# LSTM recurrence on one core: the products of the masked inputs split by columns around the recurrent products, and the order of the products ahead of the loop changed

**Trace summary.** The page is one execution under the profiler, slowest core; times in us unless marked ns, Lnnn a source line. Parts: engine busy times, 40 slices in busy tenths (PEclk is TensorE's granted clock), DMA queues, the critical chain, the costliest instruction groups (busy, mean ns, idle before and its releaser), DMA issues. The chain is left out here.

```text
span 2248.8 us, 47611 instructions
## 1 busy us (share of the span) xinstructions
PE 2037.0 (91%) x20176; PEld 1362.3 (61%) x20176; DVE 1388.5 (62%) x2276; ACT 1117.6 (50%) x2032; POOL 407.2 (18%) x328
## 2 busy tenths in 40 slices
PE   6758857999799999876889999999999999999997
PEld 1122326878643333443667777777777777777776
DVE  6869764444345555456566666666675766666665
ACT  0046122232245555322656666666666666666665
POOL 0000042211100000002422212222221312212211
PEclk9989878999989999998899999999999999999998
DMA  9900022221040000001200010100101010010000
GB/s 385 420 11 0 23 71 77 78 78 41 10 157 0 0 0 0 17 10 46 87 35 1 23 39 23 38 24 1 38 24 38 23 39 1 24 39 1 1 1 10
DMA packets 24807, 108.68 MB, mean 48 GB/s; under 512 B 2729, under 2 KB 12105, under 8 KB 16825
## 3 DMA queue, kind: packets, MB, share of 16 engines
q1 hardware_dynamic: 24642, 106.25, 13.0%
HBM read 88.90 MB, written 0.56 MB: 40 GB/s over the span
## 5 line engine op out<-in xcount | busy, mean ns | idle before, releaser
L2760 PE MATMUL gh_psH<-gh_w,gh_zT 128*128 128x256 f32 x2048 | 488.6, 384 | 0.7 <-DVE g_hacc L2704 0.7
L2760 PEld LDWEIGHTS gh_psH<-gh_w,gh_zT 128*128 128x128 f32 x2048 | 376.2, 190 | 82.7 <-issue 38.4
L2559 POOL TENSOR_TENSOR gh_p<-gh_p,gh_tot 128x800 f32<-128x800 f32 x128 | 192.4, 1524 | 814.7 <-DVE gh_tot L2688 814.7
L2597 ACT ACTIVATE gh_sq<-gh_zT 128x2048 f32<-128x2048 f32 x64 | 237.6, 3712 | 2.5 <-DVE gh_dred L2639 2.5
L2729 PE MATMUL gh_psR<-g_xT,gh_qkv 128*128 128x256 f32 x960 | 225.7, 388 | 0.0
L2729 PEld LDWEIGHTS gh_psR<-g_xT,gh_qkv 128*128 128x128 f32 x960 | 170.0, 189 | 48.6 <-ACT gh_qT L2577 13.5
L2628 ACT ACTIVATE gh_pT<-gh_psR 100x512 f32<-100x512 f32 x256 | 139.1, 594 | 97.0 <-PE gh_psR L2769 97.0
L2577 ACT ACTIVATE gh_qT<-gh_psR 128x512 f32<-128x512 f32 x240 | 143.6, 598 | 75.9 <-PE gh_psR L2729 75.9
L2618 ACT ACTIVATE gh_zT<-gh_psS 128x512 f32<-128x512 f32 x128 | 72.7, 594 | 181.4 <-PE gh_psS L2833 181.4
L2686 DVE TENSOR_REDUCE gh_tot<-gh_p 128x16 f32<-128x1600 f32 x64 | 116.4, 1819 | 71.9 <-ACT gh_p L2611 71.9
L2675 DVE TENSOR_REDUCE gh_top<-gh_psS 128x16 f32<-128x1600 f32 x64 | 116.8, 1825 | 67.9 <-PE gh_psS L2791 66.9
(11 more groups left out here) (492 smaller groups left out, 3298.3 us busy)
## 6 DMA issues: line engine op xcount, KB each, us to landing
gene_ring<-in_genes SPq DMA_DIRECT2D x39, 1120.0 KB, 11.9
gh_w<-in_g_w SPq DMA_DIRECT2D x8, 2048.0 KB
delta_y_rolled<-delta_y SPq DMA_DIRECT2D x32, 448.0 KB
gh_qkv<-in_g_qkv SPq DMA_DIRECT2D x8, 1224.5 KB, 5.4
lstm_maskB<-lstm_mask_rows SPq DMA_DIRECT2D x4, 1024.0 KB, 13.6
lstm_w<-in_lstm SPq DMA_DIRECT2D x1, 2560.0 KB
lstm_w<-in_lstm SPq DMA_DIRECT2D x1, 2048.0 KB, 7.6
delta_w<-in_delta SPq DMA_DIRECT2D x1, 1408.0 KB, 7.4
```

Of the source, the lines that this page charges most:

```text
L2559: nc.gpsimd.tensor_tensor(PR[:, spans, :, :], PR[:, spans, :, :], tot[:, spans, :].unsqueeze(3).broadcast_to([P, SPANS // 2, 4, LATENT]), ...
L2597: a(SQ[:, :, :].rearrange("p n h -> p h n"), zT[:, t.v % 2, :, :, :].rearrange("p h r t -> p h (r t)"), ACT.Square).then_inc(s["sq"], 1)
L2760: ins = mm(psH[:, 0:FF2], zT[:, t.v % 2, h, :, :].rearrange("p r t -> p (r t)"), W1[:, t.out_group % 2, h, :], start=h == 0, stop=h == GHE ...
```

**Timings so far.**

| | before |
|---|---|
| median of 3 runs | 2254.44 us (2249.39 to 2256.73) |
| the profiled execution's own time | 2250.42 us |
| its span | 2248.8 us |
| TensorE busy over the span | 2037.0 us (91%) |
| stretch 700 to 800 us (inside the loop): TensorE, VectorE, ScalarE busy | 99.58, 58.60, 58.32 us |
| granted TensorE clock, 700 to 800 us | 1.00 |
| granted TensorE clock, 600 to 640 us | 0.69 |
| `hT` of the second group, starts of first and last copy | 656.3 and 928.5 us, 63 copies |

**Reference program.**

```python
mask = (top_idx.T[:, None, :] == jnp.arange(E)[None, :, None]).astype(x.dtype)
expert_x = (mask[..., None] * flat_x[None, None]).reshape(K, E, S_, B_, I_)
...
def step(carry, xt):
    h, c = carry
    gates = xt @ Wi + h @ Wh + b
    i_, f_, g_, o_ = jnp.split(gates, 4, axis=-1)
    c = jax.nn.sigmoid(f_) * c + jax.nn.sigmoid(i_) * jnp.tanh(g_)
    h = jax.nn.sigmoid(o_) * jnp.tanh(c)
    return ((h, c), h @ Wo + bo)
...
y = jnp.einsum('ken,nk,keno->no', mask, rw, out)
```

**Patch.** In the loop, `inputs` takes a range of columns. Columns 0 to 255 are done where all 512 were, and columns 256 to 511 follow behind `recur`. The second call doesn't start a new sum. Ahead of the loop, `lessen(4, MOE)` moves from behind the bias products to ahead of the coefficient sums. VectorE's addition of the bias part goes behind the first masked inputs, and TensorE's wait for it behind the first input products.

```diff
 # VectorE
             v.tensor_copy(coefR[:, :, :], psH[:, 0, 0:GROUPS * STEPS]...).then_inc(s["coefR"], 1)
-            dve.wait_ge(s["bothps"], 2)
-            v.tensor_tensor(c.H[:, :, :], c.H[:, :, :], psP[:, :, :]..., ALU.add).then_inc(s["bo"], 1)
...
             for step in range(2):
                 for g in range(GROUPS):
                     masked_inputs(step, step, g)
+            dve.wait_ge(s["bothps"], 2)
+            v.tensor_tensor(c.H[:, :, :], c.H[:, :, :], psP[:, :, :]..., ALU.add).then_inc(s["bo"], 1)
 # TensorE
             ins.then_inc(s["bothps"], 1)
+            lessen(4, MOE)
...
             ins.then_inc(s["bothps"], 1)
-            lessen(4, MOE)
             pe.wait_ge(s["less"], MOE)
-            pe.wait_ge(s["bo"], 1)
             pe.wait_ge(s["zero"], 3)

-            def inputs(parity, g):
+            def inputs(parity, g, lo, hi):
                 bank = 2 * parity + g
                 for j in range(MEMBERS):
                     e = g * MEMBERS + j
-                    mm(psG[j * TRACK_ROWS:(j + 1) * TRACK_ROWS, bank, :],
+                    mm(psG[j * TRACK_ROWS:(j + 1) * TRACK_ROWS, bank, lo:hi],
                        xm[:, parity, e * PICKS:(e + 1) * PICKS, :].rearrange("p k b -> p (k b)"),
-                       WI[:, e * GATES:(e + 1) * GATES], start=True, stop=False)
+                       WI[:, e * GATES + lo:e * GATES + hi], start=lo == 0, stop=False)
...
                     if more(t):
                         pe.wait_ge(xm_made[g], t + 3)
                         pe.wait_ge(gates_read[g], t + 1)
-                        inputs(parity, g)
+                        inputs(parity, g, 0, GATES // 2)
                     if not last:
                         pe.wait_ge(h_T[g], t + 1)
                         recur(1 - parity, g)
+                    if more(t):
+                        inputs(parity, g, GATES // 2, GATES)
...
-                    inputs(t, g)
+                    inputs(t, g, 0, GATES)
                     if t == 0:
                         recur(t, g)
+            pe.wait_ge(s["bo"], 1)
             steps(pe, body)
```

More of the change, by code:

```diff
@@ L1509, in _ @@
                           ).then_inc(s["coefR"], 1)
-            dve.wait_ge(s["bothps"], 2)
-            v.tensor_tensor(c.H[:, :, :], c.H[:, :, :], psP[:, :, :].rearrange("p a (i d) -> p (a i) d", d=P),
-                            ALU.add).then_inc(s["bo"], 1)
             dve.wait_ge(s["zero"], 3)
@@ L1542, in _ @@
                     masked_inputs(step, step, g)
+            dve.wait_ge(s["bothps"], 2)
+            v.tensor_tensor(c.H[:, :, :], c.H[:, :, :], psP[:, :, :].rearrange("p a (i d) -> p (a i) d", d=P),
+                            ALU.add).then_inc(s["bo"], 1)
             def rest():
```

**Predicted.** The prediction took TensorE's in-order issue to bound the loop at 4.24 us a step. From 2254.4 us it took 9.3 us for the loop and 2 us for the work ahead: 2243 us, range 2236 to 2251.

**After the run.** Change in run time: -0.52%.

| | before | after |
|---|---|---|
| median of 8 runs each | 2250.52 us (2248.58 to 2256.73) | 2240.18 us (2234.98 to 2244.48) |
| ratio to before | 1 | 0.9948, 95% interval 0.9931 to 0.9965 |
| span of the profiled execution | 2248.8 us | 2235.9 us |
| one step of the loop | 4.390 us | 4.224 us |
| instructions in the span | 47611 | 49595 |

The kernel became 0.52% faster. The median of before over 8 runs is 3.9 us lower than that of the 3 runs on which the forecast was made. On 2250.5 us the interval stands for 7.9 to 15.5 us. The time of a step is taken from the copies of the second group's turned hidden state: (928.5 - 656.3) / 62 = 4.390 us before and (914.0 - 652.1) / 62 = 4.224 us after.

What follows compares the result with a forecast made beforehand.

Steps and rivals of the forecast that it cites:

- The step of the loop: In the loop: a step of 4.24 us in place of 4.39 us, 0.15 us less, 9.3 us in all.
- the new limit: In the loop: TensorE bounds a step at 2 x (0.84 + 0.85 + 0.43) = 4.24 us.
- The first term: In each half step of the loop: 0.84 us from turning to recurrence.
- the second: In each half step of the loop: 0.85 us of recurrence on TensorE.
- A group's own ring: In the loop, each group's cycle: hidden rows, turning on TensorE, recurrent products, gates, hidden rows; a step took 4.39 us.
- the 0.29 us: In the loop before the change: recurrence stood 0.29 us past the hidden state's finished copy, behind input products not needed yet.
- turning, copy and hand-overs: In the loop, ahead of the recurrence: turning 0.42 us, copy 0.30 us, hand-overs about 0.12 us, 0.84 us in all.
- the least that the prediction gave for TensorE's work in a step: In the loop: 2 x (0.38 + 0.85 + 0.85) = 4.16 us, so at most 0.23 us a step, 14 us, to gain.
- The doubled instructions: In the loop: twice the instructions and weight loads of the input products, assumed to hide in the pipeline.
- the strongest way to a slower kernel: In the loop: 0.15 us more per split set, a step of 4.54 us, kernel about 2262 us; chance of slower 0.07.
- The work ahead of the loop: Ahead of the loop: changed weights made earlier gain 0.69 us for certain, at most 2.96 us; 2 us taken.
- the bound: Ahead of the loop: at most 2.96 us to gain, down to the masked inputs being ready at 645.24.

**Why the prediction was right.**

The prediction was 2243 us, with a range of 2236 to 2251 and faster as the likely case. The measured median is 2240.18 us, 0.52% under before (ratio 0.9948, interval 0.9931 to 0.9965). The forecast was a gain of 11.3 us on a median of 2254.4 us; measured were 10.3 us on 2250.52 us.

**The main cause.** The kernel became faster because half of each group's masked-input products, 256 of 512 columns, no longer stands on TensorE between the turning of the hidden rows and the recurrent products. Before, the recurrence started 1.23 us after the turning, because 0.85 us of input products had to be issued first; after, 0.80 us. A step went from 4.390 to 4.224 us, 0.166 us less, which over 62 steps is 10.3 us. With this split alone, and the old order ahead of the loop, the step took 4.223 us and the kernel 0.9953 of before (0.9938 to 0.9967). With the products cut in the same halves but both issued ahead of the recurrence, the step took 4.363 us and the kernel 0.9993 (0.9977 to 1.0009). The place of the second half makes 0.14 us of the 0.166 us, the cut at most 0.03 us.

**The step of the loop.** The prediction took TensorE, which executes in order, as the new limit: 0.84 us from turning to recurrence, 0.85 us of recurrence and 0.43 us of the second half, so 4.24 us a step. The trace has 0.80, 0.88 and 0.43 us and a step of 4.224 us. The first term was 0.04 us too large and the second 0.03 us too small, so they nearly cancel. It said 9.3 us for the loop; the difference between first and last sigmoid is 10.3 us. Its claim that each second half makes the other group's turning wait is seen too: the hidden rows are ready at 780.19 us and turned at 780.51 us, 0.32 us later, against 0.06 us before. A group's own ring shows the whole trade. Turning to recurrence fell from 1.23 to 0.80 us, the way from the recurrence over the gates to the hidden rows stayed (3.10 and 3.11 us), and the wait for the turning rose from 0.06 to 0.32 us: 4.39 us became 4.23 us.

One reading was of one group only. The prediction saw the recurrence 0.29 us behind its copy, held up by input products alone. In the other group the copy itself ended just 0.05 us ahead of the recurrence, as it stood behind ScalarE's work on the gates, so there copy and input products held it up together. The forecast didn't rest on the 0.29 us: it took turning, copy and hand-overs anew, and in the changed kernel both copies start 0.47 us after their turnings.

The Trainium skill, "TensorE: Matmul & The Clock Gate", section "Step-by-step: what each phase is for", says that matmuls "stay in program order" and that only weight loads are pulled ahead. The trace agrees in this place: the turning's weight loads start at 780.30 us, 0.21 us ahead of its products, and the turning itself doesn't pass the input products issued from 780.08 us on.

**How far it can go.** With all 512 columns behind the recurrence the step took 5.29 us and the kernel 2306.0 us. TensorE then stands idle for 0.37 us in each half step, waiting for the copy, and afterwards issues 0.86 us of input products ahead of the other group's turning. With 384 columns ahead and 128 behind, the step took 4.161 us, the kernel 0.992 of before (0.9904 to 0.9937). There a group's own ring closes without a wait: 0.98 us from turning to recurrence, and 3.18 us from the recurrence (781.52) over sigmoid, cell and hidden rows to its next turning (784.70) make 4.16 us, and TensorE's stream makes 2 x (0.98 + 0.88 + 0.22) = 4.16 us too. That is also the least that the prediction gave for TensorE's work in a step, 4.16 us. In the even split TensorE waits 0.04 us for the copy in each half step, and its turnings wait 0.32 us for the second half.

**The doubled instructions.** The prediction assumed that twice the number of matmuls and weight loads hides in the pipeline, and named 0.15 us per group as the strongest way to a slower kernel. With both halves ahead of the recurrence they were issued in 0.86 us, whole products in 0.85 us, and the step didn't grow. The same page of the Trainium skill, section "Measured speedup vs the span model", states about 4 ns of issue for each further packed tile. By that, as an estimate, 16 more instructions would be 0.06 us a step. The trace doesn't show it; the step with the cut alone is 0.03 us shorter, and the measurement decides.

**The work ahead of the loop.** Making the last changed weights earlier was to gain between 0.69 us (a wait for ScalarE's last copy of them) and 2.96 us (down to the masked inputs), and the prediction took 2 us. The trace has 1.7 us less up to the first sigmoid (29.2 and 27.5 us behind the layer's first transposes). That this is near 2 us is in part luck, because two effects that the prediction didn't have work against each other. The first input products start 3.4 us earlier against those transposes (27.2 and 23.8 us), over the bound, as they don't have to wait for all four masked inputs: they start at 642.27 us, while VectorE works on the masked inputs from 641.61 us for 0.90 us. From there to the first sigmoid it takes 3.7 us in place of 2.0 us, and this is the granted clock (0.50 from 640 to 644 us, 1.00 from 648 to 652 us). In both kernels the clock falls from 2.4 to 1.2 GHz while the bias products run, behind 3.6 us of short coefficient sums. Before, the changed weights meet the low clock (5.61 us for what now takes 3.60 us); after, the loop's first products meet it (1.94 us in place of 1.06 us). That the short products cause the fall wasn't tried.

The size of this term is uncertain for another reason. Two executions with the old order took 29.2 and 30.8 us up to the first sigmoid, and five with the new order 27.0 to 27.6 us. So the new order gains 1.6 to 3.8 us in this stretch, and the old one varies by 1.6 us by itself, with the time at which the clock rises again (0.78 and 0.50 from 644 to 648 us). With the new order alone 1.1 us of it were left at the layer's end, and nothing could be measured in the whole (ratio 1.0003, 0.999 to 1.0015).

**The sum.** 9.3 + 2 us were forecast, and 10.3 + 1.7 us are read from the layer in one profiled execution of each kernel. The rest of the difference between the two profiled spans, 2.5 us gained ahead of the layer, 1.5 us behind the loop and 3.1 us lost later, lies in code that both kernels share. The medians differ by 10.3 us and not by the 12.9 us of the spans.

**What to carry to other kernels.**

Where an engine executes in order and a recurrence passes through it, work for a later step can be put into the time for which the recurrence waits on another engine. Size that work by the measured wait: what is more than that ahead delays this recurrence, and what stands behind delays the other group's turning. Too little ahead leaves the engine idle (0.04 us in each half step with 256 columns, 0.37 us with none). The cut itself was free here down to 128 columns of fp32 on four column groups, so the size can be tuned by running neighbours; the step was shortest with three quarters ahead. Gains of 1 to 2 us ahead of a loop drown in the clock's own changes. Read them from the stretch and not from the whole, and from more than one execution: here the stretch itself varied by 1.6 us with the same order of its work. Work moved away from a stretch of low clock leaves its place to other work, which then pays for it.

**What the hardware showed that was not expected.**

**The clock in shared layers.** The layer behind this one, whose code is the same in all kernels, took between 46.6 and 50.1 us from its own first statistics to those of the next layer: 46.7 before, 49.6 after, 47.3 with the split alone, 50.1 with the new order alone, 49.7 with both halves ahead, 46.6 with all columns behind and 47.3 with three quarters ahead. The stretch at its end shows what differs (us of the stretch, busy time and instructions of TensorE, its weight loads, VectorE, ScalarE, and GpSimd, granted clock, DMA share, GB/s). Before:

```profile
980.00:997.40 17.40, 10.99 (x208) 8.61 (x208) 11.11 (x16) 0.00 (x0) 0.07 (x2) 1.00 0.01 2
```

After:

```profile
964.00:984.30 20.30, 14.94 (x208) 11.74 (x208) 10.96 (x16) 0.00 (x0) 0.08 (x2) 0.75 0.00 1
```

The same 208 matmuls keep TensorE busy for 10.99 us at a granted clock of 1.00 and for 14.94 us at a mean of 0.75, and the stretch is 2.9 us longer. This is nearly all of the 3.1 us that the changed kernel's profiled execution lost behind the layer. The Trainium skill, "TensorE: Matmul & The Clock Gate", section "What's actually happening", says that the gate has only two levels, 1.2 and 2.4 GHz. The trace agrees: in stretches of 2 us the changed kernel has 1.00 up to 970 us, 0.50 from 972 to 980 us and 1.00 again from 982 us, so 0.75 is a mean over both. In a stretch behind the loop it went the other way: from 932 to 936 us the kernel before has a granted clock of 0.57, and the changed one has 1.00 through its output products, which gave 1.5 us there. Whether such a fall is set off by the change or by chance stays open. With the new order ahead of the loop the shared layer took 49.6, 50.1, 49.7, 46.6 and 47.3 us, so the new order alone doesn't decide it.

**The fall of the clock at the short products.** In all seven kernels the granted clock falls at the same place in the program, in either order of the work. In six it falls while the bias products run, up to about 1.8 us behind the end of the coefficient sums, and with the split alone in the last 0.6 us of the coefficient sums. The 4 us stretch with the end of the coefficient sums is at 0.73 to 0.96, and the next one at 0.50. In the first of these stretches the profile has TensorE busy for 3.95 to 4.00 us in six of the kernels. In the seventh, with three quarters ahead, it is 3.04 us, and the idle time lies behind the fall. So no idle TensorE shows just ahead of it. Only the place of the fall is shown, not its cause.

**The hand-over to an idle TensorE.** In the kernel with all columns behind, the recurrence started 0.15 us after the end of ScalarE's copy, in the changed kernel 0.05 us after it. The difference shows where TensorE had stood idle for 0.37 us, and not where its input products had just been issued. Its cause wasn't tried.
